# A graph attention stage: GpSimd's per-pair work put on VectorE and ScalarE

## The diff under test

`prepare` and `combine` are cut into parts that VectorE runs between the masks: the products at step 14 and the two subtracts at steps 21 and 27, and the four parts of `combine` at steps 4, 5, 6 and 8 of the next pair. The two heads' operations of `combine` become one each. The three roundings to bf16 go to ScalarE ahead of its masks 18, 24 and 30; four semaphores give way to two. VectorE's share of the masks goes from 26 to 25 of 64. ScalarE's last pair and VectorE's first twelve steps stand outside their loops. GpSimd keeps the division of six heads.

```diff
--- before.py
+++ after.py
@@ -33,7 +33,7 @@
 SLOPE = 0.2
 EPS = 1e-5
 RING = 5
-DVE_SHARE = 26, 64
+DVE_SHARE = 25, 64
 
 
 def on_dve(k):
@@ -214,8 +214,8 @@
         sd_free = sem("sd_free")
         g_made = sem("g_made")
         g_loaded = sem("g_loaded")
-        sums_ready = sem("sums_ready")
-        sums_used = sem("sums_used")
+        g_left = sem("g_left")
+        g_cast = sem("g_cast")
         x1_back = sem("x1_back")
         den_inverted = sem("den_inverted")
         divided = sem("divided")
@@ -265,38 +265,41 @@
                 user = k + (STEPS - 1 - k) // RING * RING - STEPS
             return STEPS * pr + user + 1 + RING
 
-        def prepare(eng, chain, pr, dst):
-
-            fh = feat[:, :, bass.ds(pr * 2 * D, 2 * D)].rearrange("p t (e d) -> p t e d", e=2)
-            for m, o in ((1, 0), (3, D + 1)):
-                fm = fac[:, m, :, bass.ds(pr * 2, 2)]
-                chain(eng.tensor_tensor(g_val[:, :, :, o:o + D], fh, fm.unsqueeze(3).to_broadcast([P, T, 2, D]), ALU.mult))
-                chain(eng.tensor_copy(g_val[:, :, :, o + D], fm))
-            chain.wait()
-            chain.do(eng.tensor_copy(dst[:, :, :, 0, :], g_val[:, :, :, :]))
-            chain.do(eng.tensor_tensor(g_val[:, :, :, :], g_val[:, :, :, :], dst[:, :, :, 0, :], ALU.subtract))
-            chain.do(eng.tensor_copy(dst[:, :, :, 1, :], g_val[:, :, :, :]))
-            chain.do(eng.tensor_tensor(g_val[:, :, :, :], g_val[:, :, :, :], dst[:, :, :, 1, :], ALU.subtract))
-            return eng.tensor_copy(dst[:, :, :, 2, :], g_val[:, :, :, :])
-
-        def combine(eng, chain, pr):
-
-            a = fac[:, 0, :, bass.ds(pr * 2, 2)]
-            c = fac[:, 2, :, bass.ds(pr * 2, 2)]
-            for e in range(2):
-                mb, md = r_h[:, e, :, 0:D + 1], r_h[:, e, :, D + 1:C]
-                chain(eng.tensor_tensor(md, s_d[:, :, e, :], md, ALU.subtract))
-                chain(eng.tensor_tensor(mb, mb, bcast(a[:, :, e], D + 1), ALU.mult))
-            chain.wait()
-            for e in range(2):
-                md = r_h[:, e, :, D + 1:C]
-                chain(eng.tensor_tensor(md, md, bcast(c[:, :, e], D + 1), ALU.mult))
-            chain.wait()
-            for e in range(2):
-                mb, md = r_h[:, e, :, 0:D + 1], r_h[:, e, :, D + 1:C]
-                chain(eng.tensor_tensor(feat[:, :, bass.ds((pr * 2 + e) * D, D)], mb[:, :, 0:D], md[:, :, 0:D], ALU.add))
-                chain(eng.tensor_tensor(den[:, :, bass.ds(pr * 2 + e, 1)], mb[:, :, D:D + 1], md[:, :, D:D + 1], ALU.add))
-            chain.wait()
+        def prepare(eng, chain, pr, dst, part):
+
+            if part == 0:
+                fh = feat[:, :, bass.ds(pr * 2 * D, 2 * D)].rearrange("p t (e d) -> p t e d", e=2)
+                for m, o in ((1, 0), (3, D + 1)):
+                    fm = fac[:, m, :, bass.ds(pr * 2, 2)]
+                    chain(eng.tensor_tensor(g_val[:, :, :, o:o + D], fh, fm.unsqueeze(3).to_broadcast([P, T, 2, D]), ALU.mult))
+                    chain(eng.tensor_copy(g_val[:, :, :, o + D], fm))
+            if part >= 1:
+                chain.wait()
+            if part in (1, 3):
+                chain(eng.tensor_copy(dst[:, :, :, part // 2, :], g_val[:, :, :, :]))
+            if part in (2, 4):
+                chain(eng.tensor_tensor(g_val[:, :, :, :], g_val[:, :, :, :], dst[:, :, :, part // 2 - 1, :], ALU.subtract))
+            if part == 5:
+                return eng.tensor_copy(dst[:, :, :, 2, :], g_val[:, :, :, :])
+
+        def combine(eng, chain, pr, part):
+
+            a = fac[:, 0, :, bass.ds(pr * 2, 2)].rearrange("p t e -> p e t")
+            c = fac[:, 2, :, bass.ds(pr * 2, 2)].rearrange("p t e -> p e t")
+            mb, md = r_h[:, :, :, 0:D + 1], r_h[:, :, :, D + 1:C]
+            if part == 0:
+                chain(eng.tensor_tensor(md, s_d[:, :, :, :].rearrange("p t e c -> p e t c"), md, ALU.subtract))
+            if part == 1:
+                chain(eng.tensor_tensor(mb, mb, a.unsqueeze(3).to_broadcast([P, 2, T, D + 1]), ALU.mult))
+            if part == 2:
+                chain.wait()
+                chain(eng.tensor_tensor(md, md, c.unsqueeze(3).to_broadcast([P, 2, T, D + 1]), ALU.mult))
+            if part == 3:
+                chain.wait()
+                chain(eng.tensor_tensor(feat[:, :, bass.ds(pr * 2 * D, 2 * D)].rearrange("p t (e d) -> p e t d", e=2),
+                                        mb[:, :, :, 0:D], md[:, :, :, 0:D], ALU.add))
+                chain(eng.tensor_tensor(den[:, :, bass.ds(pr * 2, 2)].rearrange("p t e -> p e t"), mb[:, :, :, D], md[:, :, :, D], ALU.add))
+                chain.wait()
 
         def divide(eng, chain, h0, h1):
 
@@ -377,7 +380,6 @@
         @block.gpsimd
         def _(pool):
             chain = Chain(pool, pool_did, pool_passed)
-            pool.sem_inc(sums_used, 1)
             chain.do(nc.gpsimd.memset(ident[:, :], 0.0))
             nc.gpsimd.affine_select(out=ident[:, :], in_=ident[:, :], compare_op=ALU.not_equal, fill=1.0,
                                     base=0, pattern=[[-1, P]], channel_multiplier=1).then_inc(const_ready, 1)
@@ -405,16 +407,6 @@
             pool.wait_ge(nmax_part, 1)
             nc.gpsimd.partition_all_reduce(nmax[:, 1, :], nmax[:, 0, :], P, RMAX).then_inc(nmax_ready, 1)
 
-            pool.wait_ge(exp_out, 2)
-            with pool.Fori(0, PAIRS - 1) as pr:
-                chain.body(pr, 8 + 10)
-                pool.wait_ge(g_loaded, pr + 1)
-                prepare(nc.gpsimd, chain, pr + 1, g_next).then_inc(g_made, 1)
-                pool.wait_ge(sums_ready, pr + 1)
-                combine(nc.gpsimd, chain, pr)
-                pool.sem_inc(sums_used, 1)
-                chain.end(PAIRS - 1)
-
             pool.wait_ge(g_loaded, PAIRS)
             nc.gpsimd.memset(w2_d, 0.0).then_inc(w2_zeroed, 1)
 
@@ -508,21 +500,34 @@
             chain.do(nc.scalar.activation(root[:, 0:1], epsc[:, 0:1], ACT.Sigmoid))
 
             na = sum(not on_dve(k) for k in range(STEPS))
-            with act.Fori(0, PAIRS) as pr:
-
-                chain.body(pr, 1)
+            def cast_next(pr, q):
+
+                act.wait_ge(g_left, 6 * pr + 4 + q)
+                ins = nc.scalar.activation(g_next[:, :, :, q, :], g_val[:, :, :, :], ACT.Copy)
+                ins.then_inc(g_cast if q < 2 else g_made, 1)
+
+            def pair_masks(pr, casts):
                 chain.do(nc.scalar.activation(k_cur, n_cols[:, 1, bass.ds(2 * pr, 2), :].rearrange("p h t -> p (h t)"), ACT.Copy))
-                chain.end(PAIRS)
                 for e in range(2):
                     act.wait_ge(row_loaded[e], row_of(pr, e))
-                    mine = [k for k in range(e * T, (e + 1) * T) if not on_dve(k)]
-                    for k in mine:
+                    for k in range(e * T, (e + 1) * T):
+                        if casts and k in (18, 24, 30):
+                            cast_next(pr, (k - 18) // 6)
+                        if on_dve(k):
+                            continue
                         act.wait_ge(mask_free, buffer_free(pr, k))
                         act.sem_inc(act_passed, 1)
                         nc.scalar.activation(mask[k % RING].bitcast(FP8), s_row[e], ACT.Sigmoid,
                                              bias=k_cur[:, k:k + 1], scale=STEP, saturate=False).then_inc(cmp_act, 1)
                     act.wait_ge(cmp_act, na * pr + sum(not on_dve(k) for k in range((e + 1) * T)))
                     act.sem_inc(row_free[e], 1)
+
+            with act.Fori(0, PAIRS - 1) as pr:
+
+                chain.body(pr, 1)
+                pair_masks(pr, True)
+                chain.end(PAIRS - 1)
+            pair_masks(PAIRS - 1, False)
 
             def copy_xt8(j):
                 act.wait_ge(xt_done, j + 1)
@@ -923,7 +928,6 @@
                 chain.wait()
                 dve.wait_ge(acc_free, 2 * pr + 3)
                 dve.wait_ge(sd_free, HALF * pr + HALF + 2)
-                dve.sem_inc(sums_ready, 1)
 
             def finish_head(pr, e):
 
@@ -940,15 +944,14 @@
                 dve.wait_ge(g_made, pr)
                 v.tensor_copy(aux[:, 0:T * C3].bitcast(BF16), aux[:, T * C3:2 * T * C3].bitcast(BF16)).then_inc(g_loaded, 1)
 
-            def steps(pr, k0, k1, done=(first,)):
+            def steps(pr, k0, k1, done=(first,), also=None):
                 for k in range(k0, k1):
                     if k < STEPS and mine_of[k] and k not in done:
                         compare(pr, k)
                     if k >= 1:
                         conj(pr, k - 1)
-                    if k == 7:
-
-                        dve.wait_ge(sums_used, pr + 1)
+                    if also is not None:
+                        also(k)
                     if k in (T, STEPS):
 
                         dve.wait_ge(cmp_dve, nd * pr + sum(mine_of[:k]))
@@ -961,28 +964,48 @@
 
             v.tensor_copy(n_cur, n_cols[:, 0, 0:2, :].rearrange("p h t -> p (h t)")).then_inc(cols_ready, 1)
```

(38 more changed lines are left out.)

## The computation

```python
def _L1_gnn_ref(X, A, W, att_self, att_neigh, bias):
    feats = (X @ W).reshape(-1, H, D)
    a_self = jnp.einsum('nhd,hd->nh', feats, att_self)
    a_neigh = jnp.einsum('nhd,hd->nh', feats, att_neigh)
    scores = a_self.T[:, :, None] + a_neigh.T[:, None, :]
    scores = jax.nn.leaky_relu(scores, negative_slope=0.2)
    scores = scores + (-10000000000.0 * (1.0 - A))[None, :, :]
    attn = jax.nn.softmax(scores, axis=-1)
    out = jnp.einsum('hij,jhd->ihd', attn, feats)
    out = out + bias[None, :, :]
    out = out.reshape(-1, H * D)
    return jax.nn.relu(out)
...
    x = _layernorm(x + _L0_gnn_ref(x, adj, L0_gnn_W, L0_gnn_b), axis=-1)
    x = _layernorm(x + _L1_gnn_ref(x, adj, L1_gnn_W, L1_gnn_att_self, L1_gnn_att_neigh, L1_gnn_bias), axis=-1)
    x = _layernorm(x + _L2_gnn_ref(x, adj, L2_gnn_weight), axis=-1)
    x = _layernorm(x + _L3_gnn_ref(0, x, adj), axis=-1)
```

## Where the time went without the edit

| | |
|---|---|
| median of three runs | 1235.27 us |
| the profiled execution | 1234.35 us, span 1232.6 us |
| busy: PE, VectorE (DVE), ScalarE (ACT), GpSimd (POOL) | 908.9, 979.2, 723.3, 183.7 us |
| attention, the four pairs | about 225 to 850 us of the span |
| second and third pair | 386 to 542 and 542 to 698 us |
| VectorE idle / busy, 580 to 698 us | 2.4 / 115.6 us |
| ScalarE busy, 580 to 698 us | 109.6 us |
| GpSimd busy, 542 to 580 and 580 to 698 us | 34.9 and 0.0 us |

### Profiler output for the unedited kernel

How to read it: one execution, slowest core, us unless ns; L and a number is a source line. 1 busy time by engine, 2 the same in 40 slices (tenths; PEclk the granted TensorE clock), 3 DMA queues, 4 the chain that set the end, 5 groups by cost and what they waited for, 6 DMA issues and landing times.

```text
span 1232.6 us, 45167 instructions
## 1 busy us (share of the span) xinstructions
PE 908.9 (74%) x19644; PEld 878.3 (71%) x19644; DVE 979.2 (79%) x1262; ACT 723.3 (59%) x362; POOL 183.7 (15%) x323
## 2 busy tenths in 40 slices
PE   3777775466666676655667657673899999999998
PEld 3767773366666676655667657673599999999998
DVE  5999986899998999999999999998444354344755
ACT  4777773889998699986999869992500000000000
POOL 0444440330004600037000340000000000000000
PEclk8888887779997778986988868987899999999999
DMA  8999971301001000010010100100000000000000
GB/s 283 392 406 417 405 316 45 131 3 53 20 3 71 2 35 39 3 71 2 8 66 3 71 2 3 41 3 1 1 2 2 2 2 2 2 2 2 10 14 14
DMA packets 21904, 91.01 MB, mean 74 GB/s; under 512 B 11248, under 2 KB 11504, under 8 KB 12528
## 3 DMA queue, kind: packets, MB, share of 16 engines
q1 hardware_dynamic: 20848, 88.35, 18.4%
q10 hardware_dynamic: 896, 0.20, 0.1%
HBM read 86.31 MB, written 2.23 MB: 72 GB/s over the span
## 4 chain that ended last, share of the span: by engine, by line
issue 34%; PE 31%; DVE 16%; POOL 8%; DMA 8%; ACT 1%; ACTq 0%; POOLq 0%; DVEq 0%; SPq 0%
PE bank L695 27%; DMA big<-in_adj_dram 7%; DVE big L908 4%; DVE big L787 4%; DVE mask L917 2%; DVE big L917 2%; POOL r_h L289 1%; DVE mask L908 1%; POOL g_val L277 1%; POOL g_val L279 1%; POOL g_val L274 1%; POOL g_val L273 1%; POOL r_h L293 1%; POOL aux L280 1%; PE bank L651 1%
## 5 line engine op out<-in xcount | busy, mean ns | idle before, releaser
L522 ACT ACTIVATE big<-big,cols 128x4096 fp8e4<-128x4096 f32 x152 | 551.0, 3697 | 58.5 <-PE bank L669 55.7
L669 PE MATMUL bank<-aux,big 128*128 128x54 bf16 x6656 | 233.7, 195 | 220.8 <-DVE big L908 217.8
L669 PEld LDWEIGHTS bank<-aux,big 128*128 128x128 fp8e4 x6656 | 214.6, 102 | 231.3 <-issue 231.3
L695 PEld LDWEIGHTS bank<-big,adj 128*128 128x128 fp8e4 x4096 | 337.9, 98 | 3.0 <-issue 2.9
L695 PE MATMUL bank<-big,adj 128*128 128x192 bf16 x4096 | 338.2, 246 | 2.4 <-issue 2.4
L908 DVE TENSOR_TENSOR big<-big,adj 128x1024 int32<-128x1024 int32 x208 | 271.5, 1327 | 1.3 <-ACT big L522 1.3
L468 ACT ACTIVATE root<-stat,epsc 128x8 f32<-128x8 f32 (+2 forms) x21 | 6.3, 300 | 337.7 <-DVE stat L1055 259.8
L677 PE MATMUL bank<-aux,adj 128*128 128x54 bf16 x4096 | 173.7, 199 | 0.0
L629 PE MATMUL bank<-aux,big 128*128 128x64 bf16 x3072 | 117.2, 208 | 52.9 <-POOL aux L398 52.9
L629 PEld LDWEIGHTS bank<-aux,big 128*128 128x128 fp8e4 x3072 | 114.2, 108 | 56.2 <-issue 56.2
L787 DVE TENSOR_SCALAR_CACHE_REDUCE big<-big 128x2048 uint8<-128x2048 f32 x64 | 145.7, 2278 | 7.8 <-issue 4.8
(11 more groups left out here) (152 smaller groups left out, 548.0 us busy)
## 6 DMA issues: line engine op xcount, KB each, us to landing
big<-in_adj_dram SPq DMA_DIRECT2D x64, 1024.0 KB, 6.9
big<-scratch_rows SPq DMA_DIRECT2D x7, 2048.0 KB, 7.3
big<-scratch_rows SPq DMA_DIRECT2D x4, 512.0 KB, 4.0
feat<-in_x_dram SPq DMA_DIRECT2D x2, 512.0 KB, 5.4
scratch_x<-big SPq DMA_DIRECT2D x4, 256.0 KB, 3.2
big<-scratch_x SPq DMA_DIRECT2D x1, 1024.0 KB, 5.1
out_dram<-feat SPq DMA_DIRECT2D x7, 128.0 KB, 2.0
scratch_rows<-big SPq DMA_DIRECT2D x8, 16.0 KB
```

The source lines that it names most:

```text
L522: nc.scalar.activation(mask[k % RING].bitcast(FP8), s_row[e], ACT.Sigmoid, bias=k_cur[:, k:k + 1], scale=STEP, saturate=False).then_inc(cm ...
L669: last = nc.tensor.matmul(bank[SUM_BANKS[e][it // PER_BANK]][:, c0:c0 + C3], m8[:, it * P:(it + 1) * P], g[:, jt, e, :, :].rearrange("p q ...
L695: last = nc.tensor.matmul(bank[SP_BANKS[it % ring]][:, 0:3 * F], adj8[:, jt, it * P:(it + 1) * P].bitcast(FP8), parts_of[:, w, jt, :, :].r ...
```

## Forecast, written ahead of the run

VectorE was taken to bound the kernel in the four attention pairs: -40 + 21 - 9 gives about -28 us; with 5 us taken off for pauses, about 24 are left. Predicted 1211 us, range 1202 to 1224.

## Timing with the edit

Run time went down by 2.4%.

The kernel takes 1205.89 us (median of four runs, 1204.57 to 1207.21) against 1235.43 us before: a ratio of 0.9761 with a 95% interval of 0.9742 to 0.9781, or 29.5 us less. (One correction to the text on the change: two semaphores, `sums_ready` and `sums_used`, give way to two, `g_left` and `g_cast`.)

A forecast was written before the change was run, and what follows sets the result against it.

The forecast's parts named there:

- The slowdown removed: VectorE's ANDs and compares lengthened by GpSimd's work, plus waits for its sums: some 40 us go over three prepares and combines.
- The work taken over: Products, copies and subtracts per prepare and about 3 us per combine come onto VectorE: 7 us three times, 21 in all.
- The mask share: One compare fewer per pair on VectorE gives back 2.27 us four times, 9 us.
- ScalarE nearly as long as VectorE: ScalarE's pair: 39 masks, 141 us, three casts at 1.2 and about 2 at the start, 146 against VectorE's about 148.
- the 5 us taken off: Deducted from the gain: with five mask buffers the engines can't hide all each other's pauses, above all at the pair's boundary.
- The gain by pair: In the attention, VectorE's sum of about -28 us was to take a pair from 156 to about 148 us.
- the sum: VectorE's terms over the attention, -40 + 21 - 9, about -28 us, before 5 us off for pauses.
- The feared lockstep: ScalarE's casts and VectorE's steps wait for each other, nine times a 3.7 us mask: 33 us, 1244 us; slower 0.05.

## Looking back

### Why the prediction was right, and what it missed

The main cause of the gain is that GpSimd's work had lengthened VectorE's, and VectorE bounded the attention: its ANDs and compares became 33 us shorter. With GpSimd made busy again in a buffer that no one reads, and no engine waiting for it, the changed kernel took 1233.1 us instead of 1205.89: 27 us came back, of a gain of 29.5. That the two are so close is partly chance, since GpSimd was given 170 us of work there where 103 had been taken away, and some 9 of VectorE's longer time fell on the work that it had taken over.

- **The slowdown removed** was put at about 40 us, from nine ANDs and three compares in one stretch with GpSimd at work against one without, and a 2 us wait per pair. Measured between the traces: ANDs 20.9 us shorter, compares 12.0 us shorter beyond the four that were dropped, 6.0 us of waiting for GpSimd gone; together 39.
- **The work taken over** by VectorE was put at 21 us over three pairs, from the first pair's preparing and the last pair's joining, which VectorE did already. Measured: 13.5 us of preparing and some 9 of joining in busy time, or about 21 when the 0.08 us by which neighbours overlap are taken off. GpSimd was busy 103 us with it and the casts: that engine's durations say nothing of what the work costs elsewhere.
- **The mask share**, 26 to 25 of 64, was put at 9 us. Alone in the kernel before it gave 7.5 us (1226.47 against 1233.96), and undone in the kernel after it cost 7.8 (1213.72 against 1205.89). That the new balance of the two engines made the gain is thereby ruled out: it is about a quarter of it.
- **ScalarE nearly as long as VectorE**: its pair was added up to 146 us, and in the trace after its first three pairs last 145.2 to 145.7. Its casts of 1,152 elements, estimated at 1.2 us, take 1.15.
- **What was missed**: the 5 us taken off because two nearly full engines can't hide all of each other's pauses, at the pair's boundary above all. That term was mis-sized, and its place was wrong. VectorE does wait 4.7 us instead of 1.3 for ScalarE's masks, but all of it in the first pair; at the ends of heads it waits less for TensorE, 1.8 us instead of 8.1. In the attention's main groups its idle time fell from 18.3 us to 10.9, and without the 6.0 us of waiting for GpSimd that is 12.3 to 10.9: no loss in all. ScalarE idled 12 us before its masks in the whole attention, instead of 58.5.
- **The gain by pair**: a pair was forecast to fall from 156 to about 148 us. The second and third came at 145.3 and 146 us, 11.5 and 10.8 less. The first had taken 145.7 us before and gained only 2.0, as ScalarE bounds it now; the last gained 5.4. Without the 5 us the sum had been 28, with 29.5 measured. That the waits for ScalarE that came and the waits for TensorE that went nearly cancel was in no term of it, and is luck.
- **The feared lockstep**, the casts and VectorE's steps waiting for each other at a mask's length each, did not come: ScalarE's nine casts show no idle time before them in the trace after.

Putting the rounding on ScalarE was worth more than the casts' length. With the nine roundings on VectorE the kernel took 1220.44 us, 14.5 us more, where the casts are 6.8 us busy; two stalls of some 4 us at the loop's jump back make up most of the rest.

### What to carry to other kernels

Before work is given to an idle GpSimd, compare the bounding VectorE's mean times in a stretch with GpSimd at work and one without: here an AND went from 1.24 to 1.86 us, and 103 us of "free" work on GpSimd cost VectorE 39 us, where doing most of it itself, with the roundings on ScalarE, costs 21. Of the 39 us 33 stand in no wait of the profile, only in the lengths of the operations. When two engines come out equally full, subtract for their pauses only what the trace shows; here, with a ring of five buffers, both were busy for 144 of the 145 us of the second and third pair.

### What the runs showed beyond that

Where the traces show single operations, GpSimd doesn't slow VectorE in proportion but holds an operation until its own is done. In the last pair of the kernel after, two ANDs each ended 1.2 us, one AND's length, after a GpSimd operation; undisturbed they would have ended 2.8 and 3.3 us earlier. In the kernel before a compare ended 2.15 us, nearly its own 2.35, after GpSimd's subtract. And nine more casts in VectorE's loop cost 8 us beyond their own 6.8, in two stalls where the loop jumps back, with ten more packets on an instruction queue (30 against 20); what causes these stalls is not shown.
